# Layer 0 of a two-layer transformer: the own batch's norm moved into attention 0, the last pair's closing and the last batch's statistics moved among the tiles of experts 0

## The chip, the cores and the metric

The kernel is one program on all 8 cores of one Trainium2 chip. Each core holds the whole input and computes the part of the output that is its own: half of one of the four batches. The metric is device time in microseconds (us) of the slowest core.

## The reference

Two layers of adaptive norm, attention and experts on `x` of 4 x 1024 x 128. What bears on the change is layer 0 between its attention and its experts:

```python
    h = _layernorm(x, axis=-1) * (1 + ca) + sa
    x = x + ga * _L0_attn_ref(h, ...)           # 16 heads of 64, causal
    h = _layernorm(x, axis=-1) * (1 + cb) + sb
    x = x + gb * _L0_ffn_ref(h, ...)
...
def _L0_ffn_ref(x, gate_weight, w1, b1, w2, b2):
    logits = jnp.einsum('bld,ed->ble', x, gate_weight)
    expert_k = B * L * CAPACITY
    kth_val = jnp.sort(logits.reshape(-1))[expert_k - 1]
    mask = (logits >= kth_val).astype(x.dtype)
    gates = logits * mask
    h = jax.nn.gelu(jnp.einsum('bld,ehd->bleh', x, w1) + b1, approximate=True)
    y = jnp.einsum('bleh,edh->blde', h, w2) + b2.T[None, None]
    out = jnp.einsum('blde,ble->bld', y, gates)
```

The threshold `kth_val` is one number over the logits of all four batches. A core therefore needs the attention of all batches and every token's logits before it can gate its own batch's experts.

## The kernel before

Activations lie with channels on the 128 partitions and tokens along the columns; a batch is 1024 columns, worked in chunks of 512. A core's own batch is number 0 in its order, the last one (LATE_BATCH) number 3. Products that need more than 16 bits are done in three 16-bit matmuls, on a high and a low half of each operand; GpSimd makes most low halves by a subtraction.

Attention 0 (`attention0`, line 856) runs 32 pairs of heads, 8 for each batch, in slots from -1 to 32. In slot i the pair i attends, the pair before it is closed, and the pair after it is prepared. `ORDER` is written by hand and gives each engine the sequence within a slot; each engine walks the same sequence and does its own part of every item. The closing is `earlier` (the last two units of values), `sum` (the sums of the softmax), and `out` (normalising and the output matmul, added to x). GpSimd adds the probabilities up (line 1237) and is behind the others by the end of a slot. Three banks of PSUM (pair_banks) are used in turn; a job waits until the job three turns back has freed its bank. `background` (line 783) adds small jobs behind `v`: the next batch's activations and the finished batches' statistics for the router, for all but the last batch. Slot 32 only closes pair 31, with filler matmuls on TensorE (`keep_clock`, line 446, and KEEP_WARM) between its steps.

`layer_norm_router0` (line 579) is a block of its own behind attention, and a block ends only when all engines have reached its end. It computes mean and variance of the own batch, normalises it and splits it into h_high and h_low, which the experts read. It also computes the last batch's variance for each token and its raw logits (8 pairs of narrow matmuls, lines 639 and 640), and from these and the earlier batches' statistics all logits.

`experts` (line 1478) for layer 0 runs 16 units (8 experts x 2 chunks) of 4 tiles, 64 tiles in all. TensorE runs `up` four tiles ahead of `down`; each is three matmuls of 512 columns. ScalarE does the gelu (line 1607) and the copy to 16 bits (line 1599), GpSimd the low half (line 1621), VectorE takes each finished unit out of PSUM (`evict`, line 1633). Among the tiles runs the search for the threshold, 11 rounds, 2 bits in the first and 3 in each later one. In a round VectorE sets 7 bounds, counts the logits below each (line 1420), TensorE sums the counts over the partitions (`number`, line 1568), and VectorE turns the result into the next digit of the key (lines 1430 to 1432). TensorE stands in a queue of its own: at a round's tile it waits for the counts and starts no further tile until it has them. The tile of each round is set by

```python
ROUND_FIRST, ROUND_GAP = 2, 8
GATES_AT = ((45, 46), (12, 14))
    ROUND_AT = {ROUND_FIRST + (ROUND_GAP * k) // 2: k for k in range(rounds)}
```

so rounds 0 to 10 stand behind tiles 2, 6, ..., 42. Behind tile 45 the gates are turned, and from tile 46 on one unit behind each tile is weighed with its gate (line 1667) and added up (line 1682) by VectorE. Two banks hold the spread gates, so TensorE waits for VectorE two units back. The last addition to xT (line 1688) ends the stage.

## Time and profile before

| | |
|---|---|
| median of 2 runs | 1417.98 us (1338.72 and 1497.23) |
| profiled execution, whole | 1334.05 us |
| its span on the slowest core (core 5) | 1332.3 us |
| spans of all cores | 1325.5 to 1332.3 us |
| TensorE (PE) busy | 1228.4 us, 92% |
| VectorE (DVE) busy | 961.7 us, 72% |
| ScalarE (ACT) busy | 720.9 us, 54% |
| GpSimd (POOL) busy | 799.5 us, 60% |

Times within the span count from its first instruction. A row of a timeline gives start, length, engine, line, operation and tiles; in brackets stands how long the engine was idle before it, and who ended that. "x4" after a float32 matmul of two counts each one twice, as it runs in two passes. Spans on POOL are rough. The granted clock (PEclk) is 1.00 at 2.4 GHz and 0.50 at 1.2 GHz.

### The profile page before, as it was taken

To read this page: it belongs to the slowest core of one execution; us is meant where nothing else is said; L and a number is where in the kernel's file an instruction comes from. 1 tells how busy PE (TensorE), PEld (TensorE's weight loads), DVE (VectorE), ACT (ScalarE), POOL (GpSimd) and SP (SyncE) were. 2 spreads that over 40 slices of the span, in tenths; PEclk is the share of its full clock that TensorE was granted. 3 is DMA by queue.
4 is the path that set the end of the run, shared out by engine and by line. 5 is a ranking of instruction groups with operands and counts; after the bars stand their busy time and mean duration, and the time that the engine had idled before them with its cause. 6 is when DMAs were issued, how large, how long until landed. Compare 5 with 4: busy or idle time off the path is not lost. (4 is left out here: it accounts for less than half of the span.)

```text
span 1332.3 us, 25627 instructions; the slowest of 8 cores (1325.5 to 1332.3 us)
## 1 busy us (share of the span) xinstructions
PE 1228.4 (92%) x9837; PEld 528.0 (40%) x9837; DVE 961.7 (72%) x2264; ACT 720.9 (54%) x964; POOL 799.5 (60%) x577
## 2 busy tenths in 40 slices
PE   2499999999999999999999999999989998888897
PEld 2244444444444444444444444444454434211243
DVE  3757777777777677787778777777446987788245
ACT  2165555555655556454555545554426863177686
POOL 1455677765677665666655666555726861896066
PEclk9899999999999999999999999999989999689999
DMA  7000000000000000000000000000000002220000
GB/s 233 25 9 9 9 9 10 10 17 9 9 9 10 17 1 2 1 2 1 2 1 1 1 2 1 1 1 1 2 1 1 1 1 72 59 60 25 0 1 9
DMA packets 11373, 21.22 MB, mean 16 GB/s; under 512 B 1116, under 2 KB 5468, under 8 KB 10996
## 3 DMA queue, kind: packets, MB, share of 16 engines
q1 hardware_dynamic: 7092, 17.49, 4.3%
q10 hardware_dynamic: 4160, 2.10, 0.6%
q8 instruction: 79, 1.29, 0.4%
q14 instruction: 42, 0.34, 0.1%
...
## 5 line engine op out<-in xcount | busy, mean ns | idle before, releaser
L1237 POOL TENSOR_TENSOR total<-total,probs 128x1024 f32<-128x1024 f32 (+2 forms) x320 | 545.9, 1706 | 334.6 <-PE o L1003 314.9
L1116 ACT ACTIVATE probs<-pair_banks 128x1024 f32<-128x1024 f32 (+2 forms) x320 | 240.2, 769 | 301.1 <-PE pair_banks L993 161.4
L1287 DVE CUSTOM_DVE_ANT_0 masked<-pair_banks,consts_sb 128x384 bf16<-128x384 f32 (+3 forms) x512 | 222.8, 486 | 31.9 <-PE pair_banks L1032 28.4
L1003 PE MATMUL o<-probs,values 128*64 128x512 f32 (+3 forms) x1280 | 242.4, 482 | 0.4 <-ACT probs L1116 0.4
L1290 DVE TENSOR_REDUCE maxima<-pair_banks 128x2 f32<-128x1024 f32 x128 | 156.8, 1226 | 20.8 <-PE pair_banks L1032 15.1
L1621 POOL TENSOR_TENSOR hidden_low<-active,hidden_high 128x512 f16<-128x512 f32 x100 | 116.2, 1170 | 42.9 <-ACT hidden_high L1599 36.7
L1032 PE MATMUL pair_banks<-k_high,q_high 64*128 64x512 f16 (+3 forms) x768 | 128.2, 331 | 7.3 <-DVE maxima L1287 2.7
L977 PE MATMUL pair_banks<-q_high,k_high 64*128 64x512 f16 (+3 forms) x768 | 126.9, 327 | 4.0 <-ACT probs L1116 3.4
L993 PE MATMUL pair_banks<-shift,shift_rows 64*128 64x512 f16 (+3 forms) x768 | 125.2, 323 | 0.0
L981 PE MATMUL pair_banks<-q_low,k_high 64*128 64x512 f16 (+3 forms) x768 | 125.2, 323 | 0.0
L979 PE MATMUL pair_banks<-q_high,k_low 64*128 64x512 f16 (+3 forms) x768 | 125.1, 323 | 0.0
L1003 PEld LDWEIGHTS o<-probs,values 128*64 128x64 f32 x1280 | 69.6, 135 | 102.9 <-issue 100.9
L1362 DVE SCALAR_TENSOR_TENSOR xT<-pair_banks,mod,xT 128x1024 f32<-128x1024 f32 x32 | 41.1, 1284 | 84.2 <-PE pair_banks L1079 84.2
L2069 DVE TENSOR_REDUCE quad_maxima<-small 128x1 f32<-128x512 f32 x128 | 79.2, 682 | 17.1 <-PE small L1922 16.5
L1607 ACT ACTIVATE active<-hidden,cols 128x512 f32<-128x512 f32 x100 | 69.0, 692 | 28.5 <-PE hidden L1528 23.5
L1032 PEld LDWEIGHTS pair_banks<-k_high,q_high 64*128 64x128 f16 x768 | 37.1, 93 | 112.5 <-issue 44.0
L1116 ACT ACTIVATE total<-pair_banks 128x1024 f32<-128x1024 f32 x64 | 62.0, 1021 | 28.6 <-PE pair_banks L993 28.6
L977 PEld LDWEIGHTS pair_banks<-q_high,k_high 64*128 64x128 f16 x768 | 37.3, 94 | 99.1 <-DVEq L1279 31.5
L1275 DVE SCALAR_TENSOR_TENSOR q_low<-pair_banks,bqk,q_high 128x1024 f16<-128x1024 f32 x32 | 41.1, 1284 | 47.2 <-ACT q_high L1128 47.2
L2016 ACT ACTIVATE probs<-scores 128x1024 f32<-128x1024 f32 x64 | 61.5, 1022 | 14.3 <-PE scores L1942 13.1
L1079 PE MATMUL pair_banks<-normed,w_out 128*128 128x512 f32 x128 | 62.6, 611 | 3.9 <-ACT values L1148 2.8
L1311 DVE RECIPROCAL compact<-sums_turned 32x16 f32<-32x16 f32 x256 | 62.6, 245 | 4.1
...
## 6 DMA issues: line engine op xcount, KB each, us to landing
...
```

Source lines behind the costliest of these rows:

```text
L977: pe.matmul(out[:, s, 0:n], k_high[par][rows, keys], q_high[par][rows, here], start=True, stop=False)
L979: pe.matmul(out[:, s, 0:n], k_low[par][rows, keys], q_high[par][rows, here], start=False, stop=False)
L981: pe.matmul(out[:, s, 0:n], k_high[par][rows, keys], q_low[par][rows, here], start=False, stop=False)
L993: pe.matmul(out[:, s, 0:n], chip.shift_rows[rows, :], shift[par][rows, here], start=False, stop=True).then_inc(score_ready, 1)
L1003: pe.matmul(o_psum[DH0 * s:DH0 * (s + 1), c, q0 - c * CHUNK:q0 - c * CHUNK + n], v[i % 2][:, j, s, :], probs_of(i, u)[:, s, :], start=(j = ...
L1032: first, ins = (pe.matmul(out[:, s, 0:n], q_high[par][rows, k * P:(k + 1) * P], k_high[par][rows, c * CHUNK:c * CHUNK + n], start=True, st ...
L1116: nc.scalar.activation(probs_of(i, u), src[:, :, 0:unit(u)[3]], ACT.Exp, scale=SCALE).then_inc(probs_ready, 1)
L1237: nc.gpsimd.tensor_tensor(acc, acc, probs_of(i, u), ALU.add).then_inc(added, 1)
L1287: nc.vector.tensor_tensor_reduce(masked[turn.bank][:, s, 0:n], src[:, s, 0:n], const(chip, "mask_strip")[:, CHUNK - n:], 1.0, LOWEST, ALU. ...
L1290: nc.vector.tensor_reduce(maxima[:, :, c, k:k + 1].rearrange("p s k -> p (s k)"), src[:], AX_X, ALU.max).then_inc(free, 1)
L1621: nc.gpsimd.tensor_tensor(low[t % RING][:], active[t % RING][:], high[t % RING][:], ALU.subtract).then_inc(low_ready, 1)
L2069: nc.vector.tensor_reduce(maxima[g % 2][:, j, k, c:c + 1], small[bank][:], AX_X, ALU.max).then_inc(small_free[bank], 1)
```

## The change

The block `layer_norm_router0` goes, and its work is spread over the two stages beside it:

- The own batch's norm becomes four jobs among the last batch's slots of attention: the mean behind slot 26's `v`, the variance behind slot 27's, the normalising (VectorE) in slot 30, and the scaled result with its two halves in slot 31 (ScalarE, then GpSimd).
- Slot 32 keeps only `earlier`. TensorE then runs 14 filler matmuls. The sums, the normalising, the output and the update of x of pair 31 move into `experts`: the sums ahead of tile 0, the output matmul behind tile 5.
- The last batch's mean, variance and logits move there too, the mean behind tile 7 and the narrow matmuls behind tile 10. ScalarE's roots stand behind its tile 15.
- The search starts behind tile 17 instead of 2 and has a round every 3 tiles instead of 4 (17, 20, ..., 47). The gates are turned behind tile 50 and weighed from tile 51 on. A round's bounds take one instruction instead of three, since the sign is fixed after round 0; rounds still take three bits.

```diff
-WARM_SUM, WARM_NORM2, WARM_EXPERTS, WARM_PROJECT, WARM_CLOSE1 = 6, 10, 14, 16, 14
+WARM_LAST, WARM_EXPERTS, WARM_PROJECT, WARM_CLOSE1 = 14, 14, 16, 14
...
-def layer_norm_router0(nc, chip):
...
-ROUND_FIRST, ROUND_GAP = 2, 8
-GATES_AT = ((45, 46), (12, 14))
+ROUND_FIRST, ROUND_GAP = 17, 6
+GATES_AT = ((50, 51), (12, 14))
+OUT_TILE, MEAN_TILE, LATE_TILE = 5, 7, 10
...
+OWN_JOBS = {LATE_BATCH * PAIRS + 2: "own_mean", LATE_BATCH * PAIRS + 3: "own_var",
+            LATE_BATCH * PAIRS + 6: "own_norm", LATE_BATCH * PAIRS + 7: "own_high"}
...
+    if i in OWN_JOBS:
+        jobs.append((OWN_JOBS[i],))
...
+        if i == BATCH * PAIRS and x[0] != "earlier":
+            continue
...
+                elif x[0] == "own_mean":
+                    for c in range(2):
+                        ins = pe.matmul(out[:, c, :], chip.mean_ones[:], tokens(chip.xT, OWN, c * CHUNK, CHUNK), start=True, stop=True)
+                elif x[0] == "own_var":
+                    pe.wait_ge(own_square_ready, 1)
+                    for c in range(2):
+                        ins = pe.matmul(out[:, c, :], chip.mean_ones[:], own_square[:, c, :], start=True, stop=True)
...
+            last = turns[BATCH * PAIRS - 1][("out",)]
+            pe.wait_ge(bank_free[last.bank], last.frees)
+            for _ in range(WARM_LAST):
+                pe.matmul(pair_banks[last.bank][:, 1, :], weights(0, 0, 0), chip.w_qkv[:, 0, 0:CHUNK], start=True, stop=True)
...
+                    elif x[0] == "own_mean":
+                        act.wait_ge(own_centred_ready, 1)
+                        nc.scalar.square(own_square[:], own_centred[:]).then_inc(own_square_ready, 1)
+                    elif x[0] == "own_var":
+                        act.wait_ge(own_turned_ready, 1)
+                        nc.scalar.activation(own_deviation[:], own_square[:].rearrange("p c (a b) -> p (c a) b", b=32)[:, :, 0], ACT.Sqrt,
+                                             bias=chip.eps[:, 0:1]).then_inc(own_deviation_ready, 1)
+                    elif x[0] == "own_high":
+                        act.wait_ge(own_normed_ready, 1)
+                        nc.scalar.activation(own_square[:], own_centred[:], ACT.Identity, scale=chip.mod[:, 0, CB, OWN:OWN + 1],
+                                             bias=chip.mod[:, 0, SB, OWN:OWN + 1]).then_inc(own_h_ready, 1)
+                        act.wait_ge(own_h_ready, 1)
+                        nc.scalar.copy(tokens(chip.h_high, OWN, 0, SEQ), own_square[:].rearrange("p c n -> p (c n)")).then_inc(own_high_ready, 1)
...
+                    if x[0] == "own_high":
+                        pool.wait_ge(own_high_ready, 1)
+                        nc.gpsimd.tensor_tensor(tokens(chip.h_low, OWN, 0, SEQ), own_square[:].rearrange("p c n -> p (c n)"),
+                                                tokens(chip.h_high, OWN, 0, SEQ), ALU.subtract)
...
+            def own_norm():
+                dve.wait_ge(own_deviation_ready, 1)
+                nc.vector.reciprocal(own_compact[:], own_deviation[:]).then_inc(own_compact_ready, 1)
+                dve.wait_ge(own_compact_ready, 1)
+                nc.vector.transpose(own_square[:].rearrange("p c n -> p (c n)"), own_compact[:].unsqueeze(2).broadcast_to([P, 2 * CHUNK // 32, 32]))\
+                    .then_inc(own_inverse_ready, 1)
+                dve.wait_ge(own_inverse_ready, 1)
+                nc.vector.tensor_tensor(own_centred[:], own_centred[:], own_square[:], ALU.mult).then_inc(own_normed_ready, 1)
...
-    link(nc.vector.tensor_tensor(r.trial[:, 0:n], r.key[:].broadcast_to([P, n]), chip.trial_bits[:, k, 0:n], ALU.bitwise_or))
-    bound_of(nc, link, r, r.trial[:, 0:n], n)
+    if k == 0:
+        flip_of(nc, link, r, chip.trial_bits[:, 0, 0:n], n)
+        link(nc.vector.tensor_tensor(r.bound[:, 0:n], r.flip[:, 0:n], chip.trial_bits[:, 0, 0:n], ALU.bitwise_xor))
+    else:
+        if k == 1:
+            flip_of(nc, link, r, r.key[:], 1)
+        link(nc.vector.tensor_scalar(r.bound[:, 0:n], chip.trial_bits[:, k, 0:n], r.key[:, 0:1], r.flip[:, 0:1], ALU.bitwise_or, ALU.bitwise_xor))
...
-    bound_of(nc, link, r, r.key[:], 1)
+    link(nc.vector.tensor_scalar(r.bound[:, 0:1], r.key[:], r.flip[:, 0:1], None, ALU.bitwise_xor))
...
+            def last_sums():
+                weights = chip.cols[:, ROW_AT["gate0"][0]:ROW_AT["gate0"][0] + EXPERTS]
+                for b in range(BATCH):
+                    pe.matmul(raw[:, OWN_TILES + b, :], chip.shift_wide[:, b, :], weights, start=True, stop=True)
+                for s in range(2):
+                    for c in range(2):
+                        to = QUARTER * (2 * s + c)
+                        ins = pe.matmul(gate[0][to:to + QUARTER, :], chip.sum_ones[:], chip.total[(BATCH * PAIRS - 1) % 2][:, s, c * CHUNK:(c + 1) * CHUNK],
+                                        start=True, stop=True, tile_position=(0, to))
+                ins.then_inc(late_done, 1)
+            def last_out():
+                pe.wait_ge(inverse_ready, 2)
+                for c in range(2):
+                    ins = pe.matmul(gate[c][:], chip.w_out[:, PAIRS - 1, :], normed[:, c, :], start=True, stop=True)
+                ins.then_inc(late_done, 1)
+            def late_mean():
+                pe.wait_ge(x_updated, 2)
+                for c in range(2):
+                    ins = pe.matmul(gate[c][:], chip.mean_ones[:], late_chunk(c), start=True, stop=True)
+                ins.then_inc(late_done, 1)
+            def late_tokens():
+                pe.wait_ge(late_squares, 2)
+                for c in range(2):
+                    for i in range(CHUNK // P):
+                        at = slice(i * P, (i + 1) * P)
+                        tile = c * (CHUNK // P) + i
+                        pe.matmul(token_var[:, tile:tile + 1], square[c][:, at], chip.mean_ones[:, 0:1], start=True, stop=True)
+                        ins = pe.matmul(raw[:, tile, :], centred[c][:, at], chip.gate_scaled[:, LATE_BATCH, :], start=True, stop=True)
+                ins.then_inc(late_done, 1)
...
+            if layer == 0:
+                last_sums()
...
+                if layer == 0 and t == OUT_TILE:
+                    last_out()
+                if layer == 0 and t == MEAN_TILE:
+                    late_mean()
+                if layer == 0 and t == LATE_TILE:
+                    late_tokens()
...
+                if layer == 0 and t == MEAN_TILE + AHEAD + 1:
+                    for c in range(2):
+                        act.wait_ge(late_centred, c + 1)
+                        nc.scalar.square(square[c][:], centred[c][:]).then_inc(late_squares, 1)
+                if layer == 0 and t == LATE_TILE + AHEAD + 1:
+                    act.wait_ge(late_done, 4)
+                    nc.scalar.activation(deviation[:, EARLY:], token_var, ACT.Sqrt, bias=chip.eps[:, 0:1])
+                    nc.scalar.activation(deviation[:, 0:EARLY], chip.token_squares[:], ACT.Sqrt, bias=chip.eps[:, 0:1], scale=1.0 / CH)\
+                        .then_inc(deviation_ready, 1)
...
+            def last_norm():
+                dve.wait_ge(late_done, 1)
+                nc.vector.transpose(last_turned[:], gate[0][:]).then_inc(sums_turned, 1)
+                dve.wait_ge(sums_turned, 1)
+                for c in range(2):
+                    for at in range(0, P, QUARTER):
+                        source = QUARTER * (2 * (at // DH0) + c)
+                        each = last_turned[source:source + QUARTER, :].rearrange("p (a b) -> p a b", b=32)[:, :, 0]
+                        ins = nc.vector.reciprocal(compact[at:at + QUARTER, c, :], each)
+                link(ins)
+                nc.vector.transpose(inverse[:].rearrange("p c n -> p (c n)"),
+                                    compact[:].rearrange("p c a -> p (c a)").unsqueeze(2).broadcast_to([P, SEQ // 32, 32])).then_inc(inverse_ready, 1)
+                dve.wait_ge(inverse_ready, 1)
+                nc.vector.tensor_tensor(normed[:], chip.o_raw[:], inverse[:], ALU.mult).then_inc(inverse_ready, 1)
...
+            def last_update():
+                dve.wait_ge(late_done, 2)
+                for c in range(2):
+                    nc.vector.scalar_tensor_tensor(late_chunk(c), gate[c][:], chip.mod[:, 0, GA, LATE_BATCH:LATE_BATCH + 1], late_chunk(c),
+                                                   ALU.mult, ALU.add).then_inc(x_updated, 1)
+            def late_centre():
+                dve.wait_ge(late_done, 3)
+                for c in range(2):
+                    nc.vector.tensor_tensor(centred[c][:], late_chunk(c), gate[c][:], ALU.subtract).then_inc(late_centred, 1)
...
+                last_norm()
+                evict_before(OUT_TILE - 1)
+                last_update()
+                late_centre()
+                evict_before(LATE_TILE - 1)
+                late_logits()
```

Three places show how instructions now stand. TensorE between the last values of attention (`o`) and the first `up` of experts 0, before:

```order
L1003 MATMUL o<-probs,values_1 64x256 x2
L449 MATMUL pair_banks<-consts_sb,mean_ones 128x256 x6
L1073 MATMUL pair_banks<-total,sum_ones 32x512 x4
L1096 MATMUL pair_banks<-h_high,w_qkv 128x512 x20
L1079 MATMUL pair_banks<-normed,w_out 128x512 x2
L625 MATMUL ln_raw<-cols,shift_wide 128x8 x4
L628 MATMUL ln_mean<-xT,mean_ones 128x512 x4
L632 MATMUL ln_var<-ln_square,mean_ones 128x512 x2
L639 MATMUL ln_token_var<-mean_ones,ln_square 128x1
...
L449 MATMUL ln_var<-consts_sb,mean_ones 128x256 x10
L1526 MATMUL hidden_0<-h_high,w12T 128x512
```

and of the change:

```order
L867 MATMUL o<-probs,values_1 64x256 x2
L971 MATMUL pair_banks<-w_qkv 128x512 x14
L1517 MATMUL hidden_0<-h_high,w12T 128x512
L1518 MATMUL hidden_0<-h_high,w12T 128x512
L1519 MATMUL hidden_0<-h_low,w12T 128x512
...
L1477 MATMUL number<-cols,shift_wide 128x8 x4
L1481 MATMUL gate_0<-total,sum_ones 32x512 x4
L1517 MATMUL hidden_1<-h_high,w12T 128x512
L1518 MATMUL hidden_1<-h_high,w12T 128x512
L1519 MATMUL hidden_1<-h_low,w12T 128x512
```

From the fillers on L449 to those on the second L449, all that stood between attention and the first tile is gone from the row; 14 fillers stay, and the shift matmuls and the last sums (`number` and `gate_0`) come behind the fourth `up`.

TensorE again, from the output of tile 10 of experts 0 to the next `up`, which stood side by side before; y_0 is the output of the unit, `number` the bank that the statistics and, later, the rounds share:

```order
L1530 MATMUL y_0<-hidden_high_2,w12T 128x512
L1531 MATMUL y_0<-hidden_high_2,w12T 128x512
L1534 MATMUL y_0<-hidden_low_2,w12T 128x512
L1506 MATMUL number<-mean_ones,late_square 128x1
L1507 MATMUL number<-gate_scaled,late_centred 128x8
...
L1517 MATMUL hidden_0<-h_high,w12T 128x512
L1518 MATMUL hidden_0<-h_high,w12T 128x512
```

Eight such pairs of narrow matmuls now come between; the output matmuls of pair 31 and the mean stand in the same way behind tiles 5 and 7.

VectorE from one round of the search to the next, before:

```order
L1430 TENSOR_SCALAR router_passed,router_steps<-number 128x7
L1431 CAST router_digit<-router_steps 128x1
L1432 SCALAR_TENSOR_TENSOR router_key<-router_digit,router_key 128x1
L1416 TENSOR_TENSOR router_trial<-router_key,trial_bits_sb 128x7
L1408 TENSOR_SCALAR router_flip<-router_trial 128x7
L1409 SCALAR_TENSOR_TENSOR router_bound<-router_flip,router_trial 128x7
L1420 TENSOR_SCALAR router_below,router_count<-logits,router_bound 128x256 x7
L1633 TENSOR_SCALAR y_sb<-y_1,cols 128x512
L1430 TENSOR_SCALAR router_passed,router_steps<-number 128x7
```

and of the change:

```order
L1359 TENSOR_SCALAR router_passed,router_steps<-number 128x7
L1360 CAST router_digit<-router_steps 128x1
L1361 SCALAR_TENSOR_TENSOR router_key<-router_digit,router_key 128x1
L1346 TENSOR_SCALAR router_bound<-trial_bits_sb,router_key,router_flip 128x7
L1349 TENSOR_SCALAR router_below,router_count<-logits,router_bound 128x256 x7
L1643 TENSOR_SCALAR y_sb<-y_1,cols 128x512
L1359 TENSOR_SCALAR router_passed,router_steps<-number 128x7
L1360 CAST router_digit<-router_steps 128x1
L1361 SCALAR_TENSOR_TENSOR router_key<-router_digit,router_key 128x1
L1346 TENSOR_SCALAR router_bound<-trial_bits_sb,router_key,router_flip 128x7
L1349 TENSOR_SCALAR router_below,router_count<-logits,router_bound 128x256 x7
L1359 TENSOR_SCALAR router_passed,router_steps<-number 128x7
```

Three instructions ahead of the counts (trial, flip, bound) have become one, and not every round has an eviction (y_sb) behind its counts any more.

## Rows read from the trace of the kernel before

**Rows 1.** Windows: stretch, length, busy PE, PEld, DVE, ACT, POOL, PEclk, DMA, GB/s.

```profile
820.00:830.00 10.00, 10.00 (x117) 4.66 (x116) 8.50 (x27) 3.62 (x6) 9.61 (x6) 1.00 0.01 2
...
984.30:1003.85 19.55, 19.21 (x73) 13.87 (x74) 8.85 (x20) 7.51 (x14) 2.31 (x2) 0.74 0.00 1
1003.85:1069.80 65.95, 63.08 (x289) 28.19 (x290) 56.13 (x228) 54.98 (x93) 50.88 (x45) 0.97 0.00 1
...
1080.30:1112.10 31.80, 29.17 (x120) 10.17 (x119) 29.88 (x37) 16.04 (x27) 17.31 (x15) 1.00 0.00 1
```

**Rows 2.** Timeline of POOL, end of attention 0 and the norm block.

```profile
956.26 17.73 POOL L1237 TENSOR_TENSOR total<-total,probs 128x1024 f32<-128x1024 f32 x10 [7.79 <-PE o L1003]
997.41 1.16 POOL L679 TENSOR_TENSOR h_low<-ln_h,h_high 128x512 f16<-128x512 f32 x1 [23.42 <-ACT h_high L667]
```

**Rows 3.** Timeline of PE, closing of pair 31, norm block, first tiles of experts 0.

```profile
974.04 1.06 PE L1073 MATMUL pair_banks<-total,sum_ones 128*32 128x512 f32 x8 [0.72 <-POOL total L1237]
...
980.67 1.96 PE L1079 MATMUL pair_banks<-normed,w_out 128*128 128x512 f32 x4 [1.13 <-DVE normed L1321]
...
992.14 0.28 PE L639 MATMUL ln_token_var<-mean_ones,ln_square 128*128 128x1 f32 x2
...
995.22 0.57 PE L639 MATMUL ln_token_var<-mean_ones,ln_square 128*128 128x1 f32 x2
...
1003.85 0.38 PE L1526 MATMUL hidden<-h_high,w12T 128*128 128x512 f16 x1 [0.30 <-PEq L587]
...
1009.69 0.38 PE L1526 MATMUL hidden<-h_high,w12T 128*128 128x512 f16 x1
...
1010.98 0.28 PE L1568 MATMUL number<-router_count,ones 128*128 128x3 f32 x2
```

**Rows 4.** Timelines of ACT and DVE, the root and the logits in the norm block.

```profile
991.99 1.28 ACT L658 ACT_TABLE_LOAD   x1
993.29 0.53 ACT L658 ACTIVATE ln_deviation<-ln_turned,eps 128x16 f32<-128x16 f32 x2
...
999.10 0.35 DVE L708 RECIPROCAL ln_token_inverse<-ln_token_deviation 128x32 f32<-128x32 f32 x1 [2.56 <-ACT ln_token_deviation L671]
...
1000.31 0.63 DVE L720 TENSOR_TENSOR logits<-ln_scaled_logits,ln_logit_shift 128x64 f32<-128x64 f32 x4
```

**Rows 5.** Timelines of DVE and POOL, one round of the search.

```profile
1059.60 0.15 DVE L1430 TENSOR_SCALAR_CACHE_REDUCE router_passed<-number 128x7 f32<-128x7 f32 x1
...
1059.99 1.06 DVE L1432 SCALAR_TENSOR_TENSOR router_key<-router_digit,router_key 128x1 int32<-128x1 int32 x1
...
1061.69 0.48 DVE L1420 TENSOR_SCALAR_CACHE_REDUCE router_below<-logits,router_bound 128x256 bf16<-128x256 f32 x1
...
1064.50 0.75 DVE L1633 TENSOR_SCALAR y_sb<-y,cols 128x512 f32<-128x512 f32 x1
...
1057.29 3.75 POOL L1621 TENSOR_TENSOR hidden_low<-active,hidden_high 128x512 f16<-128x512 f32 x3
```

**Rows 6.** Timelines of PE and DVE, last round, gates and weighing.

```profile
1070.13 0.39 PE L1568 MATMUL number<-router_count,ones 128*128 128x7 f32 x2
...
1076.48 0.62 PE L1573 MATMUL gates_turned<-identb,router_parts 128*24 128x128 bf16 x8 [2.06 <-DVE router_parts L1654]
...
1080.34 0.69 DVE L1667 TENSOR_TENSOR y_sb<-y_sb,gate 128x512 f32<-128x512 f32 x1 [2.53 <-PE gate L1553]
...
1088.19 1.20 DVE L1682 TENSOR_TENSOR y_sb<-y_sb 128x512 f32<-128x512 f32 x1
...
1107.79 0.68 DVE L1682 TENSOR_TENSOR y_sb<-y_sb 128x512 f32<-128x512 f32 x1
...
1111.36 0.75 DVE L1688 SCALAR_TENSOR_TENSOR xT<-y_sb,mod,xT 128x512 f32<-128x512 f32 x1
```

**Rows 7.** Granted clock, columns as in rows 1, gates and attention 1.

```profile
1069.80:1080.30 10.50, 8.44 (x38) 3.25 (x37) 7.66 (x16) 5.84 (x10) 6.14 (x6) 0.85 0.01 2
...
1142.00:1172.00 30.00, 25.92 (x72) 5.50 (x72) 24.59 (x42) 7.60 (x9) 28.23 (x22) 0.50 0.20 53
```

194 lines of the change are left out of this document (67 added, 127 removed).

## The prediction

> **What bounds the kernel now.** I read the busy time by stage first [rows 1], then the engines' timelines from the end of attention 0 to the end of experts 0 [rows 2 to 6], and last the granted clock [rows 7]. In attention TensorE is busy 10.00 of 10.00 us: what is added to its row there costs its whole length. GpSimd's last addition of attention ends at 956.26 + 17.73 = 973.99 [rows 2], and the first matmul of experts 0 starts at 1003.85 [rows 3]. Those 29.86 us hold the closing of the last pair (sums, normalising, output matmul, update of x) and the whole block of norm and router statistics, from 984.30 on at a mean granted clock of 0.74 [rows 1]. This is what the change attacks. In experts 0 two engines share the limit: up to 1069.80 TensorE is busy 63.08 of 65.95 us and VectorE 56.13, and from 1080.30 to 1112.10 VectorE is busy 29.88 of 31.80 [rows 1]. Work that moves into experts 0 therefore lands where little is free, and the router search, which needs the moved statistics, now begins late.
>
> **The change part by part.** The sum runs on the profiled execution: 1334.05 us, of which the span is 1332.3 and 1.75 lie around it. The median shown, 1417.98, is of one run at 1338.72 and one at 1497.23; the profiled execution is 0.3% below the first, and my figures belong to that one.
>
> Attention. The own batch's mean and variance are two jobs of two 512-column float32 matmuls each; such a pair takes 1.9 us (980.67 [rows 3]), so TensorE's row grows by 3.8. VectorE gets five instructions of 1024 columns or less (some 5 us), ScalarE a square, a root with two table loads, and two passes in the last slot. I take 0 for these: in attention ScalarE is busy 3.62 of 10 us and VectorE 8.50 [rows 1], and the table loads fall between the copies, not before a score. With that cover gone they cost up to 5.
>
> Start of experts 0. GpSimd's subtraction for the own batch now stands behind its last addition. A half took 1.16 [rows 2], the whole 2.3. The block's end cost 0.30 (the wait at 1003.85 [rows 3]). Start: 973.99 + 3.8 + 2.3 + 0.3 = 980.4, instead of 1003.85: 23.5 us earlier. From here I count from that start, S.
>
> Up to the last batch's statistics TensorE does four up-tiles (12 matmuls of 0.215, 2.6), the shift matmuls (0.7, estimated from their width), the last sums (1.06), eleven tiles, the output and the mean (1.9 each) and 16 narrow matmuls. A tile is six matmuls, 1010.98 - 1009.69 = 1.29 [rows 3], so eleven are 14.2. Fourteen narrow ones took 995.22 - 992.14 = 3.08, so sixteen about 3.5 [rows 3]. Sum 25.9: the statistics stand at S + 25.9. The chain on VectorE from the sums to the output matmul took 980.67 - 975.10 = 5.6 [rows 3] and has six tiles of cover, 7.7; the update and the centring have two or more tiles each.
>
> Then ScalarE: half a tile of `up` (0.65), gelu and copy (1.45, estimated), a table load of 1.28 [rows 4], two roots (0.53 [rows 4]), and 1.28 back to the gelu table. The deviations stand at S + 30. Its next gelu is 3.1 late; TensorE is ahead by some 1.6 of that, so I charge 1.5 to the tiles. VectorE's logits take 1.84 from reciprocal to last addition [rows 4], 0.2 for the copy ahead: S + 32. Round 0 counts three trials and two evictions follow, S + 35.3; TensorE waits for an output bank there, 0.5. Tile 17 ends at 25.9 + 7 x 1.29 + 1.5 + 0.5 = S + 36.9, and number 0 at S + 37.2.
>
> Rounds. They now come every three tiles instead of four. TensorE needs 3 x 1.29 + 0.28 = 4.15. VectorE needs: seven counts at 0.40, 2.8 (from 1061.69 to 1064.50 [rows 5]); an eviction of 0.7 (1064.50 [rows 5]), or without one about 0.45 for the matmul's answer; 0.39 for the two steps to the digit (1059.60 to 1059.99); the key; one bound instruction of 0.2 where there were three. The key, one number wide, takes some 0.2 or as much as GpSimd still has to run: at 1059.99 it took 1.06 and ended at 1061.05, where GpSimd's three subtractions from 1057.29 ended [rows 5]. So VectorE is the bound, with a period between 4.2 and 5.1. If TensorE waits d for the counts, its last `up` ended d + 0.65 before their end; gelu and copy (1.45) and a subtraction (1.16) follow, so the key is free about 1.96 - d behind the last count. With key, bound and counts (3.1) the period is some 5.05 - d, and d is the period less TensorE's own 4.2: 4.6. The two bind each other; I take 4.64, with both ends kept. Round 1 ends counting at S + 41.6 (37.2 + 0.6 + 0.4 + 0.6 + 2.8), round 10 nine periods later, at S + 83.4.
>
> This contention is where a rule speaks against the change: the Trainium skill's page "SBUF — State Buffer", in "Who interferes with whom", says that a VectorE instruction with two SBUF inputs and a GpSimd one that reads SBUF exclude each other for a whole instruction. The key row agrees. By that rule the late normalising and the logits too can each lose one subtraction (1.16 by the trace); they have cover, so the sum stays.
>
> Gates. From the last number at 1070.13 to the first weighing at 1080.34 were 10.2 us, with TensorE's 2.06 us wait at 1076.48 [rows 6]. The three tiles between round and gates are kept (47, 50, 51 for 42, 45, 46) and one instruction goes: 10.0, S + 93.4.
>
> Weighing. From 1080.34 to the end of the last update, 1112.11, were 31.8 us [rows 6]. One eviction fewer is left (-0.7). Adding takes 1.20 beside GpSimd and 0.68 alone [rows 6]. Twelve tiles instead of seventeen run beside it, so about three additions more run alone, -1.6. Result 29.5, S + 122.9.
>
> Clock. TensorE is idle from about 977 to S, some 3 us. The stretch with the 2.06 us wait has a mean of 0.85 [rows 7], that is 3.2 of its 10.5 us at 1.2 GHz, a loss of 1.6 (it is inside the 10.2). For the same at the start, and for the narrow matmuls, in whose old block the mean was 0.74, I take 2.5 in all, between 0 and 5.
>
> Sum: 980.4 + 122.9 + 2.5 = 1105.8 for the end that was at 1112.1. Everything behind it is unchanged and moves by 6.3: **1327.8 us**, 0.5% less. Of the 23.5 won at the start, 17 are given back because the search, not the tiles, sets the end.
>
> A second rule: the Trainium skill, "ScalarE: Activation LUTs", "What ACT_TABLE_LOAD costs", adds a drain of about 1.38 us to each switch. By it the two switches in experts 0 would cost 2.8 more, 1330.6. The trace does not bear it out: the instruction behind the load of 991.99 ran at 993.29, as soon as the 1.28 were over.
>
> **The rivals.**
> A. The short waits in every round pull TensorE down to 1.2 GHz. Slower. For it: from 1142 to 1172 the clock stood at 0.50 for 30 us though TensorE was busy 25.92 of them, with waits under 1 us. That stretch is attention 1, with other shapes [rows 7]. Against: in the old rounds, where VectorE also made TensorE wait, the mean was 0.97 [rows 1]. At the low level three tiles take 18 x 0.43 + 0.5 = 8.2, 3.6 over 4.64. Two such rounds of nine eat the 6.3; five of them give 1345.8, nine 1360.
> B. VectorE waits for GpSimd twice in a round, at the key and at the bound. For it: the key, as short as the bound, took 1.06 in an old round. Against: three instructions followed it within 0.6 (1061.05 to 1061.69 [rows 5]). Period 5.5: 9 x 0.86 = 7.7, 1335.5: no gain.
> C. GpSimd never stands in the way and the clock holds: period 4.15, 9 x 0.49 = 4.4 less, and no clock loss, 2.5 less: 1320.9. For it: TensorE's waits give GpSimd pauses that it did not have. Against: it was in the way at the key shown.
> D. The change doesn't move the start: something other than GpSimd holds the block's end (the attention jobs cost 5 more). 1332.8.
>
> **How the numbers follow.** Forecast 0.5, A 0.14, B 0.16, C 0.12, D 0.08. The forecast's own range is 1322 to 1333. C with the tables' 1.5, the bank's 0.5 and some additions uncontended ends near 1316; B with D's 5 us ends at 1340.5. So 1316 to 1341, which leaves out half of A and little else. A measurement of this kernel tells about 2%, 27 us, from no change. Faster by that would need more than the 23.5 that the start can give: 0.02. Slower by that needs A in nearly all rounds and more: 0.05. Within: 0.93.
>
> **What would show it.** Right: experts 0 starts near 980; the gap between first matmul and last update grows from 108.3 to about 125; TensorE waits about 0.4 us before most number matmuls, with VectorE named; rounds stand 4.6 apart; VectorE is busy through the weighing with TensorE's tiles done some 10 us before its end. Wrong: number matmuls without a wait (C), rounds 5.5 apart with two long integer instructions (B), granted clock 0.50 between tiles 17 and 47 (A), a first matmul after 985 (D).

## The result, and the profile after

The changed kernel takes 0.9939 of the time of the kernel before, 95% interval 0.9923 to 0.9955: medians of 1328.4 us over its runs and 1336.33 us over ten runs of the kernel before. That is 6 to 10 us less, and within the 2% band "no difference". Its profiled execution took 1330.31 us (span 1328.5, core 0); that of the kernel before 1334.05 (span 1332.3, core 5).

The slowest core is another one in each profile, so stages are compared below as means over the eight cores of the profiled execution (over cores 0 to 3 for the kernel that fills the weighing, whose other die was disturbed then). First where experts 0 starts, on GpSimd's timeline of core 0:

```profile
960.65 17.78 POOL L1127 TENSOR_TENSOR total<-total,probs 128x1024 f32<-128x1024 f32 x10 [7.79 <-PE o L867]
978.39 2.12 POOL L1143 TENSOR_TENSOR h_low<-own_square,h_high 128x1024 f16<-128x1024 f32 x1
```

The last addition of attention ends at 978.43 (973.99 in [rows 2]), and the subtraction for the own batch stands behind it. TensorE's timeline of the same core, its start, three rounds of the search and its end:

```profile
980.85 0.38 PE L1517 MATMUL hidden<-h_high,w12T 128*128 128x512 f16 x1 [2.74 <-PEq L716]
...
1024.75 0.39 PE L1567 MATMUL number<-router_count,ones 128*128 128x7 f32 x2 [1.53 <-DVE router_below L1349]
...
1029.12 0.39 PE L1567 MATMUL number<-router_count,ones 128*128 128x7 f32 x2
...
1034.23 0.39 PE L1567 MATMUL number<-router_count,ones 128*128 128x7 f32 x2 [0.82 <-DVE router_below L1349]
...
1098.21 0.60 PE L1544 MATMUL gate<-gates_b,gate_sel 24*128 24x512 bf16 x1 [1.26 <-DVE y_sb L1734]
1098.75 5.80 PE L1583 MATMUL hidden<-h_high,w12T 128*128 128x512 f16 x14
1104.85 1.96 PE L496 MATMUL ln_mean<-xT,mean_ones 128*128 128x512 f32 x4 [0.30 <-PEq L1422]
```

The first matmul is at 980.85 instead of 1003.85 [rows 3], and TensorE waits for the counts in every second round, 1.53 us in the first full one and 0.82 each time after it. The last row belongs to the next stage; the 14 fillers ahead of it take 5.80 us and end after the last update of x. VectorE's timeline shows that update, and why the rounds alternate:

```profile
1025.66 0.16 DVE L1361 SCALAR_TENSOR_TENSOR router_key<-router_digit,router_key 128x1 int32<-128x1 int32 x1
...
1030.13 0.80 DVE L1361 SCALAR_TENSOR_TENSOR router_key<-router_digit,router_key 128x1 int32<-128x1 int32 x1
...
1034.66 0.17 DVE L1359 TENSOR_SCALAR_CACHE_REDUCE router_passed<-number 128x7 f32<-128x7 f32 x1 [0.48 <-PE number L1567]
...
1068.07 0.80 DVE L1361 SCALAR_TENSOR_TENSOR router_key<-router_digit,router_key 128x1 int32<-128x1 int32 x1
...
1069.15 0.28 DVE L1369 SCALAR_TENSOR_TENSOR router_gate<-logits,router_bound 128x64 f32<-128x64 f32 x1
...
1074.66 0.69 DVE L1734 TENSOR_TENSOR y_sb<-y_sb,gate 128x512 f32<-128x512 f32 x1 [1.04 <-PE gate L1544]
...
1101.99 0.75 DVE L1755 SCALAR_TENSOR_TENSOR xT<-y_sb,mod,xT 128x512 f32<-128x512 f32 x1
```

The same one-number key takes 0.16 us in one round and 0.80 in the next (1.06 in [rows 5]); experts 0 ends at 1102.74 (1112.11 in [rows 6]). Windows of that core (columns as in [rows 1]) show the granted clock at the start, in the rounds, and at the end:

```profile
980.00:985.00 5.00, 4.16 (x12) 1.59 (x13) 0.00 (x0) 3.59 (x5) 0.94 (x2) 0.66 0.02 5
...
1040.00:1050.00 10.00, 9.10 (x44) 4.01 (x43) 9.68 (x42) 7.68 (x14) 7.35 (x7) 1.00 0.01 2
...
1096.00:1100.00 4.00, 2.39 (x6) 0.63 (x6) 4.00 (x8) 0.00 (x0) 0.00 (x0) 0.50 0.00 0
```

It is 1.00 in the rounds, but TensorE runs at 1.2 GHz for some 3 us behind the start, 3 more at the narrow matmuls and 10 in the weighing (7 to 10 on the eight cores).

All kernels of this study side by side, in us. "Attention": from its first matmul to GpSimd's last addition. "To start": from there to the first matmul of experts 0. "Number 0": from that matmul to VectorE's first step on the first round's result; then round 1, the mean of the nine periods behind it, the gates up to the first weighing, and from there to the last update of x. "Experts" is the sum of these, "end" the last update counted from attention's first matmul.

| kernel | attention | to start | number 0 | round 1 | period | gates | weighing | experts | end | ratio to before |
|---|---|---|---|---|---|---|---|---|---|---|
| before | 925.2 | 27.8 | 7.45 | 8.14 | 5.53 | 9.52 | 32.0 | 106.9 | 1059.9 | 1 |
| changed | 929.8 | 2.4 | 38.6 | 5.86 | 4.71 | 6.99 | 28.1 | 121.9 | 1054.1 | 0.9939 |
| e1 key by a scalar | 929.4 | 2.4 | 38.6 | 5.05 | 4.57 | 6.05 | 28.3 | 119.2 | 1051.0 | 0.9923 |
| e2 old bounds | 929.8 | 2.4 | 38.5 | 8.16 | 5.20 | 6.88 | 28.1 | 128.5 | 1060.8 | 1.0003 |
| e3 round every 2.5 tiles | 929.9 | 2.4 | 38.5 | 5.80 | 5.17 | 7.06 | 31.7 | 129.6 | 1061.9 | 1.0018 |
| e4 search from tile 15 | 930.0 | 2.4 | 36.6 | 5.36 | 4.73 | 7.08 | 28.4 | 120.1 | 1052.5 | 0.9927 |
| e5 before, new bounds | 926.1 | 27.6 | 7.45 | 5.91 | 5.31 | 6.99 | 31.7 | 99.8 | 1053.4 | 0.9962 |
| e6 own norm earlier | 929.0 | 0.35 | 37.1 | 5.79 | 4.71 | 6.99 | 28.1 | 120.4 | 1049.7 | 0.9915 |
| e7 weighing filled | 929.7 | 2.4 | 38.5 | 5.83 | 4.71 | 6.99 | 29.8 | 123.5 | 1055.7 | 0.9944 |
| e8 own matmuls twice | 933.1 | 2.4 | 38.5 | 5.84 | 4.71 | 6.99 | 28.2 | 121.9 | 1057.5 | 0.9951 |
| e9 before, dense rounds | 925.3 | 27.4 | 7.45 | 5.91 | 4.71 | 7.08 | 43.3 | 106.1 | 1058.8 | 0.9989 |
| e10 combined | 929.1 | 0.35 | 37.4 | 5.17 | 4.58 | 6.07 | 28.4 | 118.3 | 1047.7 | 0.9894 |
| e11 combined, more fillers in attention 1 | 928.9 | 0.35 | 37.4 | 5.37 | 4.62 | 6.06 | 28.4 | 118.9 | 1048.2 | 0.9927 |
| e12 combined again | 929.0 | 0.35 | 35.2 | 5.35 | 4.65 | 6.07 | 28.4 | 116.9 | 1046.2 | 0.9881 |

### The profile page after: what moved, and what is told of

The parts are those of the page before. It is cut to its first block and busy times, and to the rows that moved or that the text cites. A ratio compares the mean times of both kernels' runs of the same rounds, so it can differ in the third digit from the quotient of the medians.

```text
span 1328.5 us, 25522 instructions; the slowest of 8 cores (1319.9 to 1328.5 us)
## 1 busy us (share of the span) xinstructions
PE 1224.3 (92%) x9799; PEld 519.5 (39%) x9799; DVE 946.5 (71%) x2241; ACT 723.1 (54%) x963; POOL 802.1 (60%) x576
## 5 line engine op out<-in xcount | busy, mean ns | idle before, releaser
L1194 DVE CUSTOM_DVE_ANT_0 masked<-pair_banks,consts_sb 128x384 bf16<-128x384 f32 (+3 forms) x512 | 222.8, 486 | 31.9 <-PE pair_banks L896 28.4
L1197 DVE TENSOR_REDUCE maxima<-pair_banks 128x2 f32<-128x1024 f32 x128 | 156.8, 1226 | 20.8 <-PE pair_banks L896 14.9
L896 PEld LDWEIGHTS pair_banks<-k_high,q_high 64*128 64x128 f16 x768 | 37.1, 93 | 112.4 <-issue 44.0
L989 ACT ACTIVATE total<-pair_banks 128x1024 f32<-128x1024 f32 x64 | 62.0, 1021 | 28.7 <-PE pair_banks L857 28.7
```

The costliest lines, as they stand in the source:

```text
L896: first, ins = (pe.matmul(out[:, s, 0:n], q_high[par][rows, k * P:(k + 1) * P], k_high[par][rows, c * CHUNK:c * CHUNK + n], start=True, st ...
L989: nc.scalar.activation(probs_of(i, u), src[:, :, 0:unit(u)[3]], ACT.Exp, scale=SCALE).then_inc(probs_ready, 1)
L1194: nc.vector.tensor_tensor_reduce(masked[turn.bank][:, s, 0:n], src[:, s, 0:n], const(chip, "mask_strip")[:, CHUNK - n:], 1.0, LOWEST, ALU. ...
L1197: nc.vector.tensor_reduce(maxima[:, :, c, k:k + 1].rearrange("p s k -> p (s k)"), src[:], AX_X, ALU.max).then_inc(free, 1)
```

## The experiments

Two theories stood against each other. Theory: the search on VectorE sets the end of experts 0, with GpSimd in its way. Rival: TensorE's tiles do.

**e1, e2: make the search quicker, make it slower.** The key by a scalar input:

```diff
-    link(nc.vector.scalar_tensor_tensor(r.key[:], r.digit[:], ROUND_SHIFT[k], r.key[:], ALU.logical_shift_left, ALU.bitwise_or))
+    link(nc.vector.tensor_scalar(r.key[:], r.digit[:], ROUND_SHIFT[k], r.key[:, 0:1], ALU.logical_shift_left, ALU.bitwise_or))
```

> The key of each round is made by an instruction with one tensor and one per-partition scalar as inputs, instead of two tensors; nothing else differs from the changed kernel, whose experts 0 take 121.5 to 122.5 us from the first matmul to the last update of x (eight cores), with a key of 0.16 to 0.25 us in every other round and of 0.80 to 0.90 in the others. Theory (VectorE's search sets the end, and the key waits for GpSimd): every key takes about 0.2 us, the rounds stand 4.3 to 4.5 apart instead of 4.74 in the mean, and experts 0 shorten by some 3 us, to about 119. Rival 1 (the tiles set the end): keys shorten, the end stays within 0.5 us. Rival 2 (the wait moves to the next instruction): the key is short but the bound behind it takes 0.8, and nothing is gained.

Experts 0 took 119.2 us, 2.8 less; ratio 0.9923 (0.9899 to 0.9946). VectorE's groups by line of this kernel (count, then busy us and mean ns of one, then idle time ahead) show that part of the wait moved on to the bound, so rival 2 holds for 0.1 us a round; in the changed kernel the keys took 552 ns in the mean and the bounds 333:

```profile
L1346 DVE TENSOR_SCALAR router_bound<-trial_bits_sb,router_key,router_flip 128x7 int32<-128x7 int32 x10 | 4.3, 431 | 0.4
L1361 DVE TENSOR_SCALAR router_key<-router_digit,router_key 128x1 int32<-128x1 int32 x11 | 2.4, 214 | 0.4
```

Then the other way, the bounds as they were:

```diff
-        link(nc.vector.tensor_scalar(r.bound[:, 0:n], chip.trial_bits[:, k, 0:n], r.key[:, 0:1], r.flip[:, 0:1], ALU.bitwise_or, ALU.bitwise_xor))
+        link(nc.vector.tensor_tensor(r.trial[:, 0:n], r.key[:].broadcast_to([P, n]), chip.trial_bits[:, k, 0:n], ALU.bitwise_or))
+        bound_of(nc, link, r, r.trial[:, 0:n], n)
```

> One part of the change undone: the bounds of a round and of the gates are made in three instructions again (OR with the key, flip, XOR) instead of one. Theory (VectorE's search sets the end): 0.26 us more in each of ten rounds, experts 0 take some 2.6 us longer than 122.0, about 124.6. Rival 1 (TensorE's tiles set the end): no change of the end, within 0.5. Rival 2 (GpSimd finishes in the longer pause, and the key's wait shrinks by what the bounds grow): between 0 and 1 us.

It took 6.6 us more, not 2.6, and the whole gain was gone: 1.0003 (0.9987 to 1.0018). VectorE, GpSimd and then TensorE on core 0, first full round:

```profile
1020.25 1.09 DVE L1351 TENSOR_TENSOR router_trial<-router_key,trial_bits_sb 128x7 int32<-128x7 int32 x1
1021.37 1.08 DVE L1339 TENSOR_SCALAR router_flip<-router_trial 128x7 int32<-128x7 int32 x1
1022.49 1.16 DVE L1340 SCALAR_TENSOR_TENSOR router_bound<-router_flip,router_trial 128x7 int32<-128x7 int32 x1
```

```profile
1014.58 10.34 POOL L1637 TENSOR_TENSOR hidden_low<-active,hidden_high 128x512 f16<-128x512 f32 x9 [3.14 <-ACT hidden_high L1604]
```

```profile
1026.62 0.59 PE L1573 MATMUL number<-router_count,ones 128*128 128x7 f32 x2 [3.58 <-DVE router_below L1355]
```

Each of three instructions over seven numbers took as long as one of the GpSimd subtractions beside them (nine in 10.34 us; 1.16 in [rows 2]). TensorE waited 3.58 us here (3.58 to 3.76 on the eight cores), and on seven of the eight the clock then stood at 1.2 GHz for some 7 us in all. On the eighth, whose clock held, experts 0 took 125.7 us, 3.8 more than in the changed kernel: 2.3 of it in round 1 and 1.3 in the nine periods. So the theory's 0.26 a round did not come either; the stalls of one round, and some 3 us of slow clock behind them, did. Both runs speak for the search as what sets the end of the changed kernel; the tiles as its bound are out.

**e5: the bounds alone.** The one-instruction bounds of the change, put into the kernel before, and nothing else.

> One part of the change alone, in the kernel before: a round's bounds and the gates' bound by one instruction (and the sign fixed once), everything else as before. In the kernel before, rounds stand 5.53 us apart while TensorE needs 4 tiles of 1.29 and 0.25 for the number, 5.42. Theory (with a round every four tiles the tiles are the bound and the bounds are cover): 0.1 us in each of nine rounds and 0.2 in the gates, experts 0 from first matmul to last update 106.9 -> about 105.8; the time falls by 1 us, no difference that can be told. Rival (the bounds are on the path in the kernel before as well, and the rewriting is what wins): 0.35 to 0.5 less in each round, 3.5 to 5 us less.

This is where my theory fell. Experts 0 shrank by 7.1 us, and the ratio is 0.9962 (0.9948 to 0.9975). Of the 7.1, round 1 gave 2.2, the nine periods 2.0, the gates 2.5 and the weighing 0.4. The first round of the kernel before, on VectorE (core 5), is the pattern that e2 brought back:

```profile
1011.69 0.89 DVE L1432 SCALAR_TENSOR_TENSOR router_key<-router_digit,router_key 128x1 int32<-128x1 int32 x1
1012.62 1.08 DVE L1416 TENSOR_TENSOR router_trial<-router_key,trial_bits_sb 128x7 int32<-128x7 int32 x1
1013.74 1.08 DVE L1408 TENSOR_SCALAR router_flip<-router_trial 128x7 int32<-128x7 int32 x1
1014.85 1.08 DVE L1409 SCALAR_TENSOR_TENSOR router_bound<-router_flip,router_trial 128x7 int32<-128x7 int32 x1
```

Groups by line over all rounds, kernel before:

```profile
L1432 DVE SCALAR_TENSOR_TENSOR router_key<-router_digit,router_key 128x1 int32<-128x1 int32 x11 | 9.5, 864 | 0.4
...
L1416 DVE TENSOR_TENSOR router_trial<-router_key,trial_bits_sb 128x7 int32<-128x7 int32 x10 | 3.6, 357 | 0.3
L1408 DVE TENSOR_SCALAR router_flip<-router_trial 128x7 int32<-128x7 int32 x10 | 2.6, 262 | 0.3
L1409 DVE SCALAR_TENSOR_TENSOR router_bound<-router_flip,router_trial 128x7 int32<-128x7 int32 x10 | 2.6, 257 | 0.3
```

and with the one-instruction bounds, core 0:

```profile
L1422 DVE TENSOR_SCALAR router_bound<-trial_bits_sb,router_key,router_flip 128x7 int32<-128x7 int32 x10 | 10.2, 1021 | 0.4
...
L1437 DVE SCALAR_TENSOR_TENSOR router_key<-router_digit,router_key 128x1 int32<-128x1 int32 x11 | 3.1, 280 | 0.4
```

Key and bounds sink from 18.3 us to 13.3. One of them still waits a whole subtraction in each round, now the bound, but never three in a row. TensorE's wait ahead of the gates falls from 2.06 [rows 6] to 0.75 (core 0), and the drop of the granted clock there [rows 7] is gone on all eight cores:

```profile
1070.82 0.62 PE L1578 MATMUL gates_turned<-identb,router_parts 128*24 128x128 bf16 x8 [0.75 <-DVE router_parts L1659]
```

So the kernel before with this one edit ends experts 0 at 1053.4, the changed kernel at 1054.1. The rest of the change, by far the larger part, won nothing up to there: its start is 21.5 us earlier than with the bounds alone (1001.7 and 980.2 on the clock of the span), but its search begins 9.6 us *later* (1009.2 and 1018.8); closer rounds give back 5.4 of that and a weighing with five tiles fewer beside it 3.5. The whole times leave the rest a little: 0.9939 against 0.9962 is some 3 us. The two intervals overlap, and no stage up to the end of experts 0 shows these 3 us; whether they are real, and where they would lie, is open.

**e9: the density alone.** In that kernel, rounds every three tiles as in the changed one:

```diff
-ROUND_FIRST, ROUND_GAP = 2, 8
-GATES_AT = ((45, 46), (12, 14))
+ROUND_FIRST, ROUND_GAP = 2, 6
+GATES_AT = ((35, 36), (12, 14))
```

> The kernel before with the one-instruction bounds and with the changed kernel's density of the search, a round every three tiles (2, 5, ... 32), gates behind tile 35, weighed from tile 36; the norm stays a block of its own and nothing of the closing moves. With the bounds alone experts 0 took 99.8 us and ended at 1101.5 in the mean of the cores, 0.7 ahead of the changed kernel. Theory (now the tiles bind): the search ends at 62.8 us from the first matmul (7.4 + 5.9 + 9 x 4.71 + 7.0), 28 tiles and 16 spreads are left, 36.1 + 3.5, and the last unit's weighing 2: about 101 to 103, nothing gained over the bounds alone; moving the closing away from the start has its use only where the search is no longer what waits. Rival (the density of the rounds is what wins): 9 x 0.6 less, 94.

The rounds came 4.71 apart, and yet experts 0 took 106.1 us, 6.3 more than with the bounds alone and 3 more than the upper end expected (ratio 0.9989). TensorE's windows on core 0 show why; it is busy without a gap behind the gates:

```profile
1067.00:1085.00 18.00, 18.00 (x75) 6.34 (x74) 15.85 (x21) 12.22 (x22) 12.12 (x11) 1.00 0.01 2
1085.00:1104.00 19.00, 19.00 (x86) 7.87 (x84) 11.11 (x15) 15.93 (x27) 15.54 (x14) 1.00 0.00 1
```

Here the tiles bind; from the first weighing on it took 43.3 us, where the terms of the expectation, 36.1, 3.5 and 2, make 41.6 (its range left part of them out). In this kernel the earlier end of the search is worth nothing, as the tiles are left over.

**e3: rounds every 2.5 tiles in the changed kernel** (`ROUND_GAP` 5, gates behind tile 45).

> A round every 2.5 tiles (behind tiles 17, 19, 22, ... 42) and the gates behind tile 45, weighed from tile 46. Theory (a round lasts as long as VectorE needs, whatever TensorE does): rounds 4.3 to 4.5 us apart, since TensorE's longer wait (about 1.2 us in each round) lets GpSimd finish before the key; the search is 3 us shorter. But 18 tiles instead of 13 stand beside the weighing, five GpSimd subtractions more that each slow an addition by 0.52: 2.6 us longer there. Experts 0 take about 121.6, within 1 us of the changed kernel's 122.0. Rival 1 (the tiles set the end): TensorE's added waits of about 0.9 us in nine rounds come on top, +8 us. Rival 2 (those waits pull the granted clock down): rounds of 6 to 7 us, +15 us or more.

7.6 us longer, ratio 1.0018 (1.0004 to 1.0032). TensorE on core 0, and windows of the stretch behind the first wait:

```profile
1025.89 0.39 PE L1567 MATMUL number<-router_count,ones 128*128 128x7 f32 x2 [2.68 <-DVE router_below L1349]
...
1036.75 0.39 PE L1567 MATMUL number<-router_count,ones 128*128 128x7 f32 x2 [2.15 <-DVE router_below L1349]
```

```profile
1026.00:1027.00 1.00, 1.00 (x7) 0.53 (x8) 0.89 (x6) 0.00 (x0) 0.00 (x0) 1.00 0.00 0
1027.00:1030.00 3.00, 3.00 (x9) 1.12 (x8) 2.96 (x14) 1.98 (x4) 1.15 (x1) 0.53 0.00 0
```

Behind many of the waits of 2.1 to 2.8 us, not all of them, the clock falls to 1.2 GHz for some 3 us, two to four times on every core, and VectorE then waits for TensorE, up to 1.8 us. That is rival 2, but smaller than I gave it: nine periods 4.1 us longer in sum. The weighing is 3.5 longer (theory 2.6).

**e4, e6: earlier starts.** The search from tile 15 (`ROUND_FIRST` 15, gates behind tile 48), and the own norm one slot earlier:

```diff
-            LATE_BATCH * PAIRS + 6: "own_norm", LATE_BATCH * PAIRS + 7: "own_high"}
+            LATE_BATCH * PAIRS + 5: "own_norm", LATE_BATCH * PAIRS + 6: "own_high"}
```

> The search starts behind tile 15 instead of 17, rounds every three tiles as before, gates behind tile 48. In the changed kernel VectorE has counted round 0 at 35.5 us behind the first matmul of experts 0, and TensorE comes to that round's matmul only at 38.2. Theory (the search sets the end, and its first round waits for a tile, not for the logits): number 0 comes 2.6 us earlier, and so does each later round; two tiles more stand beside the weighing, +1.0. Experts 0 take about 120.4. Rival 1 (ScalarE's two table loads, and the evictions, hold the first rounds anyway): the second round's start is where it was, 122.0. Rival 2 (the tiles set the end): 122.0 with an earlier search.

> The own batch's normalising stands one slot earlier (29 instead of 30) and its scaled result and halves one slot earlier (30 instead of 31), so that GpSimd's subtraction for h_low no longer stands behind its last addition. In the changed kernel that subtraction takes 2.12 us and the first matmul of experts 0 comes 2.41 us behind the last addition. Theory (the start is set by GpSimd's end): first matmul 0.3 us behind the last addition, start and end of experts 0 both 2.1 us earlier, and the clock loss of 1.5 us in the first matmuls shrinks as TensorE is idle for a shorter time. Rival (GpSimd's row is full in the last batch's slots too): the last addition ends 2.1 us later, and the start does not move.

e4: 1.9 us off experts 0, and the next stage starts 0.30 behind the last update again (0.9927). Number 0 came 2.0 earlier instead of 2.6, and the weighing grew by 0.3 instead of 1.0, so that two misses cancel. e6: 4.4 us off the end (0.9915, 0.9898 to 0.9933). Its GpSimd and TensorE, core 0:

```profile
949.21 2.14 POOL L1143 TENSOR_TENSOR h_low<-own_square,h_high 128x1024 f16<-128x1024 f32 x1
957.03 17.76 POOL L1127 TENSOR_TENSOR total<-total,probs 128x1024 f32<-128x1024 f32 x10 [5.69 <-PE o L867]
```

```profile
975.14 0.38 PE L1517 MATMUL hidden<-h_high,w12T 128*128 128x512 f16 x1 [0.66 <-PEq L716]
```

The subtraction is ahead of the last additions, which did not get later (rival out), and with 0.66 instead of 2.74 us of idling the clock stays at 2.4 GHz at the start on all cores. Experts 0 themselves shrink by 1.6 in the mean: by 2.0 on six cores, and by 0.3 on two whose clock stood at 1.2 GHz for 7 us at the narrow matmuls.

**e7, e8: the clock at the end, and attention's price.** Fillers between the last spreads:

```diff
+                    for _ in range(8 if g == spread else 4):
+                        pe.matmul(hidden[0][:], w_up[:, 0, 0, :], chip.h_high[:, 0:CHUNK], start=True, stop=True)
                 spread_gate(g)
```

> Filler matmuls on TensorE while it waits for VectorE in the weighing behind the last tile: eight ahead of the first spread of gates behind the tiles, four ahead of each later one. In the changed kernel the granted clock is 0.50 from about 1093 to 1103 us, the 14 fillers at the end take 4.7 to 5.8 us instead of 3.0, and the next stage's first matmul comes 1.0 to 2.1 us behind the last update of x (0.31 in the kernel before). Theory (the idle waits pull the clock down, and the fillers at the end, then slow, stand in the way): clock 1.00 through the weighing, next stage 0.3 behind the last update, 1.4 us won. Rival 1 (the clock falls all the same): nothing won. Rival 2 (the fillers delay the spreads): weighing longer than 28.1 us. About the slow-clock stretch in attention 1, 30 us on some cores and 43 to 48 on others, neither theory says anything; if its length depends on the clock before it, it will be seen here.

It missed. The long wait lies one spread earlier than my fillers, and they then run slow and in the way:

```profile
1092.67 0.53 PE L1544 MATMUL gate<-gates_b,gate_sel 24*128 24x512 bf16 x1 [2.09 <-DVE y_sb L1739]
...
1095.07 3.59 PE L1582 MATMUL hidden<-h_high,w12T 128*128 128x512 f16 x8
```

The weighing grew by 1.6 (rival 2), the gap to the next stage shrank from 1.7 to 0.5: no gain shows (0.9944, 0.9922 to 0.9965, two executions). For e8 the own batch's four matmuls were issued twice:

> The four matmuls for the own batch's mean and variance in attention 0 are issued twice each (the second overwrites the first). Theory (TensorE's row in attention is full, so a pair costs its whole 1.9 us, two pairs 3.8): GpSimd's last addition of attention ends 3.8 us later than in the changed kernel (977.8 in the mean of the cores), and everything with it. Rival (the matmuls lie beside the waits of GpSimd's additions, and the 4.5 us by which attention grew come from VectorE's and ScalarE's added steps): under 1 us.

Attention grew by 3.4 us, close to the theory's 3.8.

**e10, e11, e12: the edits that paid, together.**

> The changed kernel with three edits together: the key by a scalar input (alone 2.8 us off experts 0), the search from tile 15 and the gates behind tile 48 (alone 1.9), the own batch's norm one slot earlier (alone 2.9 off the start, 1.6 off experts 0). Theory (all three lie on the one chain from GpSimd's last addition over the logits, the search and the gates to the last weighing): they add up, first matmul at about 977, experts 0 at 115 to 116, last update of x near 1093, some 9 us ahead of the changed kernel; ratio to the kernel before 0.987 to 0.989. Rival 1 (an earlier search meets logits that are not ready, and the tiles take over as bound): 117 to 119, ratio 0.990 to 0.992. Rival 2 (the slow-clock stretch in attention 1 gets longer and takes it back): the update near 1093, but a stage behind it over 198 us on all cores.

Ratio 0.9894 (0.9878 to 0.9910), experts 0 118.3 us, 2 to 3 above the sum of the single gains and inside rival 1's range. Windows of core 5, this kernel:

```profile
988.00:992.00 4.00, 4.00 (x16) 1.84 (x15) 1.22 (x2) 2.08 (x4) 3.16 (x3) 1.00 0.00 0
992.00:996.00 4.00, 4.00 (x13) 1.65 (x11) 0.47 (x2) 1.87 (x4) 2.31 (x2) 0.81 0.01 2
```

> The combined kernel once more. In its first profile experts 0 took 118.3 us where its three edits, each alone, add up to 115 to 116, and the granted clock had a mean of 0.81 to 0.9 on all cores between about 991 and 1005 us, tile matmuls 0.265 us apart, ahead of every instruction in which it differs from the kernel with the early norm, whose clock was 1.00 there. Theory (that stretch, not the program, took the missing 2 to 3 us): where it does not come, experts 0 take 115 to 116.5. Rival (the logits are not ready for tile 15 once the start is earlier, so that the first edit and the third share their gain): 117 to 119 without such a stretch, VectorE's first count starting 35 us or more behind the first matmul.

In this execution, on another chip, the same stretch stood at 1.00:

```profile
992.00:996.00 4.00, 4.00 (x17) 1.84 (x16) 1.41 (x2) 2.26 (x4) 2.20 (x2) 1.00 0.01 2
```

The ratio was 0.9881 (0.9863 to 0.9898), the lowest of the study: 1320.48 us against 1337.01. Experts 0 took 115.8 us on three cores, the sum of the single gains, and 117.5 on the other five: three had the clock at 1.2 GHz for some 3 us behind round 1, two for some 7 us at the narrow matmuls (3 us there, on two of the first three, cost nothing). VectorE's first count starts 32 us behind the first matmul (34 on the last two cores), so the logits are ready and the rival is out: on the cores whose clock held, the edits add up.

> The combined kernel with five filler matmuls instead of one in each step of attention 1 that comes before its first scores. From the first matmul of attention 1 to the end of the span the cores take 192.8 us where the granted clock stands at 0.50 for 30 us, and 198 to 200 where it does for 43 to 48; which core shows which changes from execution to execution, and the slowest core sets the time. Theory (TensorE's waits for VectorE's maxima in those steps let the clock fall, and its low level then makes TensorE the bound): with fillers the clock holds, the stretch goes or shrinks on all cores, and that part takes 185 to 193. Rival (the clock falls all the same, and the fillers then cost 0.43 us each in some 12 steps): 195 to 215, slower than the combined kernel by up to 15.

The rival came: 0.9927, slower than e10 by 4.6 us. The low stretch did shrink, from 30 or 44 us to 17 to 20 on five cores and to shorter pieces on the rest; windows of core 2:

```profile
1148.00:1154.00 6.00, 4.70 (x26) 1.32 (x27) 4.87 (x9) 5.38 (x6) 5.65 (x5) 0.54 0.25 75
...
1166.00:1172.00 6.00, 5.51 (x36) 1.04 (x36) 4.79 (x9) 4.75 (x7) 5.67 (x5) 1.00 0.16 52
```

but the part behind the first matmul of attention 1 took 198.8 to 205.2 us (194.0 to 201.1 in e10). So between cores and executions of one kernel the length of that stretch goes with the stage's length, but it is not shown to cause it.

## Why the prediction came out as it did

The time came out where it was forecast, 0.9939 where 1327.8 of 1334.05 is 0.9953. The steps did not all hold, and the account of what pays was wrong. That the total fits is in part luck: on the slowest cores of the two profiles experts 0 ended 9.4 us earlier instead of 6.3, and the part behind it, forecast as unchanged, took 5.6 us longer.

- **Start.** 980.4 forecast, 980.85 on core 0, 980.2 in the mean. The "23.5 us earlier" leaned on core 5, whose closing and block took 29.9 us; the mean of the cores is 27.8, and the start moved by 20.8 in the mean.
- **Attention.** 3.8 for the matmuls: e8 measured 3.4. Attention grew by 4.6, so the steps "taken as 0" cost about 1.
- **To number 0.** S + 38.2 (1019.04) for S + 37.2. The clock charge of 2.5 lies here: some 3 us at 1.2 GHz behind the start, and 3 more at the narrow matmuls. In e6, where the clock holds at the start, number 0 comes 1.5 earlier.
- **Round 1.** Counts ended at S + 43.8 for S + 41.6. Mis-sized: its key took 0.90, two flips stand ahead of its bound, and the bound took 0.72.
- **Period.** 4.71 for 4.64, and by the mechanism given: VectorE bound, TensorE waiting, GpSimd in the way of the key. e1 confirms the price of that contention (2.8 us in all). The rounds alternate between 4.47 and about 5 instead of settling, and TensorE waits 0.82 us in every second one where about 0.4 in most was forecast.
- **Gates.** 7.6 us (1067.06 to 1074.66) for 10.0. The step "the three tiles are kept and one instruction goes: 10.0" failed: with fewer instructions to stall, TensorE's wait fell from 2.06 to 0.94 and the clock did not drop (e5, the bounds alone, gives the same 2.5 us).

```profile
1072.29 0.62 PE L1572 MATMUL gates_turned<-identb,router_parts 128*24 128x128 bf16 x8 [0.94 <-DVE router_parts L1721]
```

- **Weighing.** 28.1 for 29.5. With the gates this outweighs the misses ahead: the end came at 1102.74, 3.1 us before the forecast's 1105.8.
- **"Everything behind it is unchanged"** failed. The clock falls in the weighing, the 14 fillers take 5.80 us, and the next stage starts 2.11 us behind the last update on core 0 (1.7 in the mean) instead of 0.31. In the two profiles, attention 1 and what follows took 3.8 us more on the slowest core, but the mean of the cores is the same within 0.4 (196.2 and 196.6): seven cores at 195.5 to 196.0 and one at 198.8 before, three at 192.8 and five at 198.4 to 199.8 now, and the slowest core sets the time.
- **What pays.** "Of the 23.5 won at the start, 17 are given back because the search sets the end" is right in kind (20.8 and 15.0 in the mean of the cores), and the search does set the end. But I put the new bound at 0.2 us where three instructions had followed the key within 0.6, and looked at it as a detail of the period. Up to the end of experts 0 the bounds are the whole gain: alone they bring its end 6.5 us forward, the whole change 5.8, and without them the rest is 1.0003. Most of their worth in e5 came in round 1 and at the gates (2.2 and 2.5 of 7.1), less in the period. What decided is when the logits are ready, the length of the rounds, and how much is left beside the weighing; the earlier start alone decides nothing.

Rival A did not come in the changed kernel (clock 1.00 in the rounds), but e2 and e3 show its mechanism behind many of their waits above 2 us. Rival B's end, no gain, is what e2 gives. C fell with the keys of 0.80, D with the start. The contention rule of the Trainium skill ("SBUF — State Buffer", "Who interferes with whom") also says that a VectorE instruction with at most one SBUF input stays out of GpSimd's way unless it runs in a two-port mode, which `tensor_scalar` can enter. The key by a scalar in e1 fits the first half (eleven keys, 214 ns in the mean); the bound, also with one tensor input, took 1021 ns in e5, and no run here shows in which mode.

Left open: what sets the length of the low-clock stretch in attention 1, and why all eight cores of e10 ran at 0.81 some 10 to 27 us behind their first matmul.
